# Masked attention in a two-layer graph kernel: two heads at a time per block of rows, with shared mask tiles

## The chip, the cores and the metric

The kernel runs on one core of one Trainium2 chip. Times are device microseconds (us) of one execution; three were made. A core has TensorE (PE, matmuls), VectorE (DVE), ScalarE (ACT), GpSimd (POOL) and SyncE (SP), with their own instruction streams, and 16 DMA engines.

## What is computed

Two layers over 4096 nodes with 512 features. Layer 0 is attention with 8 heads of 64, masked by a dense 4096 x 4096 adjacency; layer 1 sums up to 64 neighbours.

```
def _L0_gnn_ref(x1, x2, v, adj):
    q = x1.reshape(n, HEAD_SIZE, -1).transpose(1, 0, 2) * SCALE
    k = x2.reshape(n, HEAD_SIZE, -1).transpose(1, 0, 2)
    vv = v.reshape(n, HEAD_SIZE, -1).transpose(1, 0, 2)
    scores = jnp.einsum('hnd,hmd->hnm', q, k)
    scores = jnp.where(adj > 0, scores, NEG_FILL)
    attn = jax.nn.softmax(scores, axis=-1)
    out = jnp.einsum('hnm,hmd->hnd', attn, vv)
    return out.transpose(1, 0, 2).reshape(n, -1)
...
h = jnp.maximum(_layernorm(x, axis=-1), 0.0)
x = x + _L0_gnn_ref(h, L0_gnn_x2, L0_gnn_v, adj)
h = jnp.maximum(_layernorm(x, axis=-1), 0.0)
x = x + _L1_gnn_ref(h, adj, ...)    # first 64 neighbours: mean, linear, leaky relu
```

## The kernel before

Four stages follow each other. `attention_inputs` normalises x, transposes it into queries (q_scr in DRAM), splits the first head's keys on GpSimd into two parts held in k_st, and converts the first adjacency tiles. `attention` is three quarters of the time. `linear` and `neighbours` are layer 1.

In `attention` a step is one head and 256 rows (two blocks of 128); there are 8 x 16 = 128 steps, and two steps are a pair: 64 pairs p, 8 to a head. A step has 16 slots, a pair 32: slot i writes scores of 128 rows by 512 keys (L414, ps), two slots a piece of 1024. VectorE adds the mask to a piece and takes its maximum (L741, prx or prt; cmax), and after four pieces reduces to nmax (L498): at the end of slots 7, 15, 23 and 31 of a pair. ScalarE takes the exponential (L537). The second half of the keys is transposed by TensorE (L435) to pt_sb; the first half is transposed in 32 x 32 blocks by VectorE (L505), at slots 11, 13, 19 and 21 of its step, and its blocks are brought to their partitions by DMAs of SP (`move_quadrants`, L594: ptx from prx, 8 DMAs of 128 KB after the transpose of slot 19, 8 more after that of slot 21). The products with the values (PV, L452 and L455) come in four bursts; the first, at slot 35 of the step (that is slot 3 of the step after next), waits for all 16 moves. Each engine's stream is written out slot by slot, so the lags at the top of the file set the order.

The mask tile of 128 rows is 1 MB of bf16. In the first 8 pairs, four tiles (`mask0` to `mask3`) serve a pair. GpSimd loads the adjacency with a cast (`MaskSteps.load`, L152) into two buffers that lie in `weights`, when VectorE has converted the tile before; VectorE converts it (L159) in two halves, and SP stores each half to mask_scr (L166). From pair 8 on, SP loads each mask tile for the next pair as soon as its last reader is done (L573, waiting on s_msk through `passed`, L77). Keys and values of one head are resident. At a head change GpSimd loads the four quarters of k_st (L713), each when the last step of the head has read it, and of v_st (L722); during a head it splits the next head's keys, an eighth per pair (`split_part`, L667 to L676, to k_scr), and splits each step's queries (`queries`, L656 and L658, q_st). SP, GpSimd and the others take their instructions strictly in order: a wait holds up everything behind it.

## Time and profile before

| | us |
|---|---|
| median of the runs | 3652.62 |
| lowest, highest | 3637.47, 3653.6 |
| profiled execution | 3647.88 |
| its span | 3646.3 |
| attention, first score matmul to last nmax | 119.7 to 2797.4 |

The profile is of one execution. "Busy" counts instructions that compute; a wait is put to what released it. A DMA share is the mean busy share of the 16 DMA engines; it can pass 1 a little. DMA queue q1 has what SP issues, q0 what GpSimd issues; the last number of an issue row is the median time from issue to landing. In a timeline a row begins with start and duration in us, and what stands in brackets is the idle time before it and its releaser. PEclk is the granted clock of TensorE as a share of full speed.

### The profile page before, as it was taken

To read this page: it belongs to the slowest core of one execution; us is meant where nothing else is said; L and a number is where in the kernel's file an instruction comes from. 1 tells how busy PE (TensorE), PEld (TensorE's weight loads), DVE (VectorE), ACT (ScalarE), POOL (GpSimd) and SP (SyncE) were. 2 spreads that over 40 slices of the span, in tenths; PEclk is the share of its full clock that TensorE was granted. 3 is DMA by queue.
4 is the path that set the end of the run, shared out by engine and by line. 5 is a ranking of instruction groups with operands and counts; after the bars stand their busy time and mean duration, and the time that the engine had idled before them with its cause. 6 is when DMAs were issued, how large, how long until landed. Compare 5 with 4: busy or idle time off the path is not lost. (4 is left out here: it accounts for less than half of the span.)

```text
span 3646.3 us, 68064 instructions
## 1 busy us (share of the span) xinstructions
PE 3376.3 (93%) x20736; PEld 2320.2 (64%) x20736; DVE 2637.1 (72%) x3960; ACT 2154.0 (59%) x3892; POOL 417.2 (11%) x654
## 2 busy tenths in 40 slices
PE   1688889998999999899999999998999898999999
PEld 1455556666666666666666666666666343777777
DVE  3567667776776777677767767776775666999996
ACT  2455556776776677677667766776776222444443
POOL 2111111111111111111111111110000000000000
PEclk9789999999999999999999999999999999999999
DMA  8999998888888888888988888888885432222221
GB/s 220 246 264 256 268 276 237 242 237 233 240 241 236 237 240 242 236 235 239 247 236 230 239 235 249 231 244 228 226 222 148 113 115 91 80 87 103 86 104 52
DMA packets 274094, 746.60 MB, mean 205 GB/s; under 512 B 84176, under 2 KB 125136, under 8 KB 236752
## 3 DMA queue, kind: packets, MB, share of 16 engines
q1 hardware_dynamic: 249216, 657.12, 63.3%
q0 software_dynamic: 24320, 84.95, 10.1%
q10 hardware_dynamic: 464, 3.15, 0.3%
q8 instruction: 75, 1.23, 0.1%
q14 instruction: 19, 0.16, 0.0%
HBM read 428.34 MB, written 81.79 MB: 140 GB/s over the span
## 5 line engine op out<-in xcount | busy, mean ns | idle before, releaser
L414 PE MATMUL ps<-k_st,q_st 128*128 128x512 f32 x4096 | 1362.8, 435 | 110.8 <-issue 39.4
L546 ACT ACTIVATE pt_sb<-pt 128x512 f32<-128x512 f32 x1024 | 606.9, 593 | 883.1 <-PE pt L435 882.8
L452 PE MATMUL po<-ptx,v_st 128*64 128x256 f32 x4096 | 1007.4, 389 | 36.2 <-DMA ptx<-prx 31.1
L455 PE MATMUL po<-pt_sb,v_st 128*64 128x256 f32 x4096 | 1007.4, 389 | 0.0
L741 DVE CUSTOM_DVE_ANT_0 prx<-ps,mask 128x1024 f32<-128x1024 f32 x512 | 627.2, 1225 | 402.8 <-PE ps L414 370.0
L414 PEld LDWEIGHTS ps<-k_st,q_st 128*128 128x128 f32 x4096 | 667.4, 193 | 361.7 <-issue 179.1
L741 DVE CUSTOM_DVE_ANT_0 prt<-ps,mask 128x1024 f32<-128x1024 f32 x512 | 617.4, 1206 | 289.7 <-PE ps L414 278.6
L452 PEld LDWEIGHTS po<-ptx,v_st 128*64 128x64 f32 x4096 | 524.7, 138 | 450.2 <-issue 226.3
L505 DVE STREAM_TRANSPOSE prx<-prx 128x1024 f32<-128x1024 f32 x512 | 634.9, 1240 | 2.4 <-ACT prx L537 2.4
L435 PE MATMUL pt<-ident,prt 128*128 128x128 f32 x4096 | 623.7, 276 | 0.0
L537 ACT ACTIVATE prx<-prx,nmax 128x1024 f32<-128x1024 f32 x512 | 586.7, 1146 | 17.5 <-DVE nmax L498 17.5
L435 PEld LDWEIGHTS pt<-ident,prt 128*128 128x128 f32 x4096 | 513.6, 143 | 127.9 <-issue 5.6
L537 ACT ACTIVATE prt<-prt,nmax 128x1024 f32<-128x1024 f32 x512 | 588.0, 1148 | 0.0
L455 PEld LDWEIGHTS po<-pt_sb,v_st 128*64 128x64 f32 x4096 | 524.8, 138 | 0.0
L1135 PE MATMUL p_o<-y_hi,keep_t 128*128 128x512 f32 x1024 | 412.8, 403 | 0.3 <-ACT keep_t L1099 0.3
L1135 PE MATMUL p_o<-y_lo,keep_t 128*128 128x512 f32 x1024 | 401.5, 392 | 0.0
L1099 ACT ACTIVATE keep_t<-p_k 128x1024 fp32r<-128x1024 bf16 x128 | 131.5, 1027 | 282.0 <-PE p_k L1124 281.9
L1056 DVE TENSOR_TENSOR_SCAN seen<-edge 128x4096 bf16<-128x4096 bf16 x32 | 278.1, 8692 | 19.4 <-ACT edge L771 11.6
L958 PE MATMUL pl<-weights,ht 128*128 128x512 f32 x512 | 228.7, 600 | 0.0
L656 POOL CAST q_st<-q_raw 128x256 fp32r<-128x256 f32 x128 | 51.9, 405 | 1531.8 <-DMA q_raw<-q_scr 1208.9
L1135 PEld LDWEIGHTS p_o<-y_hi,keep_t 128*128 128x128 f32 x1024 | 193.4, 189 | 38.6 <-ACT keep_t L1099 0.5
L1135 PEld LDWEIGHTS p_o<-y_lo,keep_t 128*128 128x128 f32 x1024 | 193.3, 189 | 37.8
(80 smaller groups left out, 2039.2 us busy)
## 6 DMA issues: line engine op xcount, KB each, us to landing
ptx<-prx SPq DMA_DIRECT2D x2048, 128.0 KB, 2.7
mask<-mask_scr SPq DMA_DIRECT2D x225, 1024.0 KB, 5.6
weights<-in_adj POOLq DMA_DIRECT2D x32, 1024.0 KB, 11.5
mask_scr<-mask SPq DMA_DIRECT2D x64, 512.0 KB, 11.8
weights<-mask_scr SPq DMA_DIRECT2D x31, 1024.0 KB, 5.2
q_raw<-q_scr SPq DMA_DIRECT2D x256, 64.0 KB, 4.8
k_raw<-in_x2t POOLq DMA_DIRECT2D x112, 128.0 KB, 3.8
k_scr<-k_part POOLq DMA_DIRECT2D x56, 256.0 KB, 4.3
```

Source lines behind the costliest of these rows:

```text
L414: last = pe.matmul(ps[:, i // 2 % 2, i % 2 * CW:(i % 2 + 1) * CW], q_st[:, a, half, b * P:(b + 1) * P], c.k_st[:, ck * CW:(ck + 1) * CW], ...
L435: last = pe.matmul(pt[:, g % 2, m, b * P:(b + 1) * P], prt[a][:, b, key:key + P], c.ident[:, :], is_transpose=True, start=True, stop=True)
L452: pe.matmul(po[0:DH, a, 0:ROWS], c.v_st[:, 2 * BK * w + m, :], ptx[:, a, :, :, 32 * x:32 * x + 32].rearrange("p r b n -> p b r n"), start= ...
L455: last = pe.matmul(po[DH:P, a, 0:ROWS], c.v_st[:, 2 * BK * w + BK + m, :], pt_sb[:, (GPB * w + m // TG) % TRING, m % TG, :], start=x == 0, ...
L505: dve.transpose(probabilities(a, b, piece), probabilities(a, b, piece)).then_inc(s_xt, 1)
L537: act.activation(probabilities(a, b, piece), probabilities(a, b, piece), ACT.Exp, bias=nmax[:, a, b:b + 1], accum_out=rsum[:, a, b, piece: ...
L546: act.activation(pt_sb[:, g % TRING], pt[:, g % 2], ACT.Copy).then_inc(s_pt, 1)
L741: return dve.tensor_tensor_reduce(out=out, in0=scores, in1=mask, scale=1.0, scalar=LOWEST, op0=ALU.add, op1=ALU.max, accum_out=top)
L958: last = pe.matmul(dst[:, b, :], ht[:, b, k, :], weights[:, n, k, :], start=k == 0, stop=k == KB - 1)
L1056: dve.tensor_tensor_scan(seen[:, :], edge[b][:, :], edge[b][:, :], 0.0, ALU.add, ALU.max)\
L1099: act.activation(keep_t[:, g % 2], p_k[:, g % 2], ACT.Copy).then_inc(s_kt, 1)
L1135: last = pe.matmul(p_o[:, i, :], keep_t[:, g % 2, m, :], y[:, G * g + m, :], start=(g == 0 and m == 0 and s == 0), stop=(g == NG - 1 and m ...
```

## The change

A pass is now two heads over all rows: 16 pairs (PPS) to a pass, 4 passes. Step 0 of a pair is the first head of the pass, step 1 the second, on the same 256 rows. So a pair needs two mask tiles instead of four; each is filled by halves (quarter k of a pair is tile k // 2, half k % 2). k_st, v_st and the first stage's k_raw hold two heads. The adjacency comes by halves into four buffers; 16 pairs convert instead of 8, each for the next pair, at slots 21, 25, 29 and 33. SP and GpSimd have new orders. Keys of a new pass are loaded per head in the last pair of the pass before, values in the first pair of the new one. The biases, formerly loaded with the weights, are loaded at the start of `linear`, where att comes in two DMAs per tile.

```diff
-MPP = 2 * RB
-PRE_MASKS = MPP - 1
-MASK_PAIRS = NB // MPP
+PPS = NB // RB
+PASSES = PAIRS // PPS
+HALF = N // 2
+ADJS = 4
...
-    k_scr = nc.dram_tensor("k_scr", (H - 1, P, N), FR).ap()
+    k_scr = nc.dram_tensor("k_scr", (H - 2, P, N), FR).ap()
...
-    c.k_st = sb("k_st", [P, N], FR)
-    c.v_st = sb("v_st", [P, NB, DH], F32)
-    c.mask = [sb(f"mask{k}", [P, N], BF16) for k in range(MPP)]
-    c.adj_raw = weights[:, :, :, :].bitcast(BF16).rearrange("p b k c -> p b (k c)")
+    c.k_st = sb("k_st", [P, 2, N], FR)
+    c.v_st = sb("v_st", [P, 2, NB, DH], F32)
...
-        self.s_adj = [sem(f"s_adj{b}") for b in range(2)]
+        self.s_adj = [sem(f"s_adj{r}") for r in range(ADJS)]
         self.s_conv = sem("s_conv")
-        self.s_mask = [[sem(f"s_mask{k}{b}") for b in range(2)] for k in range(MPP)]
-    def load(self, pool, adj, t, k):
-        pool.dma_start(self.c.adj_raw[:, k % 2, :], adj[bass.ds(t * P, P), :]).then_inc(self.s_adj[k % 2], 16)
-    def convert(self, dve, p, k, b):
-        cols = slice(b * (N // 2), (b + 1) * (N // 2))
-        dve.wait_ge(self.s_adj[k % 2], 16 * (MPP // 2 * p + k // 2 + 1))
-        ge(dve, self.s_mask[k % MPP][b], 16 * (p + k // MPP))
-        dve.tensor_scalar(self.c.mask[k % MPP][:, cols], self.c.adj_raw[:, k % 2, cols], 0, NEG,
+        self.s_mask = [[sem(f"s_mask{b}{h}") for h in range(2)] for b in range(RB)]
+    def load(self, pool, adj, p, k):
+        b, h = divmod(k, 2)
+        pool.dma_start(self.c.adj_raw[:, k, :], adj[bass.ds((RB * p + b) * P, P), h * HALF:(h + 1) * HALF])\
+            .then_inc(self.s_adj[k], 16)
+    def convert(self, dve, p, k):
+        b, h = divmod(k, 2)
+        dve.wait_ge(self.s_adj[k], 16 * p + 16)
+        ge(dve, self.s_mask[b][h], 16 * p)
+        dve.tensor_scalar(self.c.mask[b][:, h * HALF:(h + 1) * HALF], self.c.adj_raw[:, k, :], 0, NEG,
                           ALU.is_le, ALU.mult).then_inc(self.s_conv, 1)
 
...
+            def load_head(e):
+                for g in range(LK):
+                    cols = slice(g * N // LK, (g + 1) * N // LK)
+                    for half in range(2):
+                        act.dma_start(k_raw[half * DH:(half + 1) * DH, e, cols], x2t[e * DH:(e + 1) * DH, cols])\
+                            .then_inc(s_k0[e][g], 16)
+                act.dma_start(c.v_st[:, e], v[e]).then_inc(s_v0, 16)
+            load_head(0)
             act.wait_ge(s_var, 1)
             act.activation(std, var, ACT.Sqrt).then_inc(s_std, 1)
+            load_head(1)
...
+            def first_keys(e):
+                for q in range(KC):
+                    n = KC * e + q
+                    if q % (KC // LK) == 0:
+                        pool.wait_ge(s_k0[e][q * LK // KC], 32)
+                    if n > 0:
+                        pool.wait_ge(c.s_ksplit, n)
+                    cols = slice(q * KW, (q + 1) * KW)
+                    split_keys(pool, c, c.k_st[:, e, cols], k_raw[:, e, cols], n)
+            first_keys(0)
+            for k in range(ADJS):
+                masks.load(pool, adj, 0, k)
+            first_keys(1)
+            pool.wait_ge(s_v0, 32)
+            for k in range(ADJS - 1):
+                pool.wait_ge(masks.s_conv, k + 1)
+                masks.load(pool, adj, 1, k)
...
-                    if head is not None and second and q == -2:
-                        for g in range(KL // BURSTS * w, KL // BURSTS * (w + 1)):
-                            pe.wait_ge(s_v[g], 16 * head)
+                    if turn is not None and second and q >= -2:
...
+                                         c.k_st[:, a, ck * CW:(ck + 1) * CW], start=half == 0, stop=half == 1)
...
+                    if a == 0 and piece % 2 == 0 and converting:
+                        dve.wait_ge(masks.s_conv, ADJS * p + 2 * b + piece // 2 + 1)
+                    if a == 0 and piece % 2 == 0 and not converting:
+                        dve.wait_ge(s_mld[b][piece // 2], 16 * (p - PPS) + 16)
...
-                k = PRE_MASKS + i // 8
-                if converting and i % 4 == 1 and (not isinstance(p, int) or MPP * p + k < NB):
-                    if not isinstance(p, int) or MPP * p + k >= MPP:
-                        dve.wait_ge(s_msk, PIECES * (MPP * (p - 1) + k + 1))
-                    masks.convert(dve, p, k, i // 4 % 2)
+                for k in range(ADJS):
+                    later = i - CPS - CPB // 2 * k - 5
+                    if converting and later == 0 and (not isinstance(p, int) or p + 1 < PPS):
+                        dve.wait_ge(s_msk, CPS * p + CPB + 2 * k + 2)
+                        masks.convert(dve, p + 1, k)
+                    if converting and later == -SLOTS:
+                        ge(dve, s_msk, CPS * p - CPB + 2 * k + 2)
+                        masks.convert(dve, p, k)
...
+            def load_mask(p, k):
+                b, h = divmod(k, 2)
+                sp.wait_ge(s_msk, CPS * p + CPB + 2 * k + 2)
+                if isinstance(p, int):
+                    sp.wait_ge(masks.s_mask[b][h], 16 * PPS)
+                passed(sp, s_sp_passed)
+                t = RB * ((p + 1) & (PPS - 1)) + b
+                sp.dma_start(mask[b][:, h * HALF:(h + 1) * HALF],
+                             mask_scr[bass.ds(t, 1), :, h * HALF:(h + 1) * HALF].rearrange("o p n -> (o p) n"))\
+                    .then_inc(s_mld[b][h], 16)
...
-            def ahead(p, converting=False, prefetch=True):
-                for a in range(2):
-                    s = 2 * p + a
-                    for b in range(RB):
-                        k = RB * a + b
-                        if converting and (not isinstance(p, int) or MPP * p + PRE_MASKS + k < NB):
-                            t = MPP * p + PRE_MASKS + k
-                            for hf in range(2):
-                                masks.store(sp, mask_scr, t, hf, (PRE_MASKS + k) % MPP)
-                        if not converting and prefetch:
-                            sp.wait_ge(s_msk, CPB * s + PIECES * (b + 1))
-                            if isinstance(p, int):
-                                for hf in range(2):
-                                    sp.wait_ge(masks.s_mask[k][hf], 16 * MASK_PAIRS)
-                            passed(sp, s_sp_passed)
-                            load_mask(k, MPP * ((p + 1) & (SPH // 2 - 1)) + k)
-                        if b == 0 and (not isinstance(s, int) or s >= BEHIND):
-                            store((a - BEHIND) % 2, s - BEHIND)
-                    if prefetch:
-                        sp.wait_ge(s_qs, s + 1)
-                        load_q(a, s + 2)
+            def ahead(p, converting=False, loading=True, prefetch=True):
+                def next_mask(k):
+                    if converting and (not isinstance(p, int) or p + 1 < PPS):
+                        masks.store(sp, mask_scr, p + 1, k)
+                    if not converting and loading:
+                        load_mask(p, k)
+                last = ADJS - 1
+                if converting:
+                    masks.store(sp, mask_scr, p, last)
+                if not isinstance(p, int) or p > 0:
                     for piece in range(XPIECES):
-                        move_quadrants(p, a, piece)
+                        move_quadrants(p - 1, 1, piece)
+                if prefetch:
+                    sp.wait_ge(s_qs, 2 * p + 1)
+                    load_q(0, 2 * p + 2)
+                if not isinstance(p, int) or p > 1:
+                    store(p - 2, 1)
+                next_mask(0)
+                move_quadrants(p, 0, 0)
+                next_mask(1)
+                move_quadrants(p, 0, 1)
+                if prefetch:
+                    sp.wait_ge(s_qs, 2 * p + 2)
+                    load_q(1, 2 * p + 3)
+                if not isinstance(p, int) or p > 0:
+                    store(p - 1, 0)
+                next_mask(2)
+                if not converting:
+                    next_mask(3)
...
+            def adjacency(p, k):
+                pool.wait_ge(masks.s_conv, ADJS * (p - 1) + k + 1)
+                passed(pool, s_pool_passed)
+                masks.load(pool, adj, p, k)
+            def next_keys(p, turn, e):
+                w = N // KL
+                for g in range(KL):
+                    pool.wait_ge(s_qk, SLOTS * p + CPS * e + CPB + CPL * (g + 1))
+                    passed(pool, s_pool_passed)
+                    pool.dma_start(c.k_st[:, e, g * w:(g + 1) * w],
+                                   k_scr[bass.ds(2 * turn + e, 1), :, g * w:(g + 1) * w].rearrange("o p n -> (o p) n"))\
+                        .then_inc(s_k[e][g], 16)
+            def next_values(p, turn, e):
+                w = NB // KL
+                for g in range(KL):
+                    pool.wait_ge(s_pv, 2 * BURSTS * p - 2 * BURSTS + BURSTS * e + g + 1)
+                    passed(pool, s_pool_passed)
+                    pool.dma_start(c.v_st[:, e, g * w:(g + 1) * w],
+                                   v[bass.ds(2 * turn + e, 1), :, g * w:(g + 1) * w].rearrange("o p t c -> (o p) t c"))\
+                        .then_inc(s_v[e][g], 16)
+            def prepare(p, part=None, adjacencies=0, keys=None, values=None):
+                if values is not None:
+                    next_values(p, values, 0)
+                if adjacencies > 0:
+                    adjacency(p + 1, ADJS - 1)
+                if part is not None:
+                    split_part(p, *part)
+                if keys is not None:
+                    next_keys(p, keys, 0)
+                queries(0, 2 * p + 2)
+                for k in range(adjacencies - 1):
+                    adjacency(p + 2, k)
+                if values is not None:
+                    next_values(p, values, 1)
+                if keys is not None:
+                    next_keys(p, keys, 1)
+                queries(1, 2 * p + 3)
...
+            prepare(0, (0, 0), ADJS)
+            with pool.Fori(1, KC) as p:
+                prepare(p, (0, p), ADJS)
+            with pool.Fori(KC, PPS - 2) as p:
+                prepare(p, (1, p - KC), ADJS)
+            prepare(PPS - 2, (1, KC - 2), 1)
+            prepare(PPS - 1, (1, KC - 1), keys=0)
+            with pool.Fori(1, PASSES - 1) as g:
+                prepare(PPS * g, (2 * g, 0), values=g)
+                with pool.Fori(1, KC) as j:
+                    prepare(PPS * g + j, (2 * g, j))
+                with pool.Fori(0, KC - 1) as j:
+                    prepare(PPS * g + KC + j, (2 * g + 1, j))
+                prepare(PPS * g + PPS - 1, (2 * g + 1, KC - 1), keys=g)
+            prepare(PPS * (PASSES - 1), values=PASSES - 1)
+            with pool.Fori(PPS * (PASSES - 1) + 1, PAIRS - 1) as p:
+                prepare(p)
...
+    biases = ctx.enter_context(nc.sbuf_tensor("biases", [P, 2, D], F32))
...
+                for e in range(2):
+                    sp.dma_start(att[:, k, :, e, :],
+                                 att_rows[e, bass.ds(j, 1), b].rearrange("o p g d -> (o p) g d")).then_inc(s_ald[k], 16)
...
+            for n, src in enumerate((bnb, bline)):
+                sp.dma_start(biases[:, n, :], src).then_inc(s_bias, 16)
...
+            dve.wait_ge(s_bias, 32)
```

Two places, of the engines that the steps below speak of. First SP in pair 1, where masks are still being stored (ptx<-prx0 are the moves of step 0, prx1 those of step 1, mask_scr<-mask the stores). Before:

```order
L578 DMA q_raw<-q_scr 64x256 x2
L594 DMA ptx<-prx0 32x1024 x16
L166 DMA mask_scr<-mask1 128x2048 x2
L583 DMA att_scr<-att_sb 128x128
L166 DMA mask_scr<-mask2 128x2048 x2
L578 DMA q_raw<-q_scr 64x256 x2
L594 DMA ptx<-prx1 32x1024 x16
```

After:

```order
L599 DMA q_raw<-q_scr 64x256 x2
L167 DMA mask_scr<-mask0 128x2048
L617 DMA ptx<-prx0 32x1024 x8
L167 DMA mask_scr<-mask0 128x2048
L617 DMA ptx<-prx0 32x1024 x8
L599 DMA q_raw<-q_scr 64x256 x2
L606 DMA att_scr<-att_sb 128x128
L167 DMA mask_scr<-mask1 128x2048
```

The 16 moves of a step went in one run after its queries; now the moves of step 0 stand in two runs of 8, each behind a store of a quarter of the next pair's masks, and that store waits for VectorE to convert the quarter. The moves of step 1 stand at the head of the next pair.

Second GpSimd at the first change of keys (k_raw, k_part and k_scr are the split of an eighth of a head's keys, q_st the queries, k_st and v_st the resident keys and values). Before, end of head 0:

```order
L667 DMA k_raw<-in_x2t 64x512 x2
L136 CAST k_part<-k_raw 128x512
L138 TENSOR_TENSOR k_part<-k_raw,k_part 64x512
L674 DMA k_scr<-k_part 128x512
L656 CAST q_st<-q_raw 128x256
L658 TENSOR_TENSOR q_st<-q_raw,q_st 128x256
L713 DMA k_st<-k_scr 128x1024 x4
L656 CAST q_st<-q_raw 128x256
L658 TENSOR_TENSOR q_st<-q_raw,q_st 128x256
L722 DMA v_st<-in_v 128x512 x4
```

After, end of the first pass:

```order
L697 DMA k_raw<-in_x2t 64x512 x2
L135 CAST k_part<-k_raw 128x512
L137 TENSOR_TENSOR k_part<-k_raw,k_part 64x512
L704 DMA k_scr<-k_part 128x512
L721 DMA k_st<-k_scr 128x1024 x4
L686 CAST q_st<-q_raw 128x256
L688 TENSOR_TENSOR q_st<-q_raw,q_st 128x256
L721 DMA k_st<-k_scr 128x1024 x4
L686 CAST q_st<-q_raw 128x256
L688 TENSOR_TENSOR q_st<-q_raw,q_st 128x256
```

The four key loads of a head are now eight: four ahead of the queries of the next pair's step 0, four ahead of those of step 1, and no value load stands in this pair.

## Rows read from the trace of the kernel before

**Rows 1.** Page part 1: busy us, share of the span and instructions by engine.

```profile
PE 3376.3 (93%) x20736; PEld 2320.2 (64%) x20736; DVE 2637.1 (72%) x3960; ACT 2154.0 (59%) x3892; POOL 417.2 (11%) x654
```

**Rows 2.** Stretches: each engine's busy time, TensorE clock, DMA share, GB/s.

```profile
154.00:509.00 355.00, 297.46 (x1836) 198.62 (x1836) 238.17 (x389) 196.33 (x374) 59.65 (x93) 0.91 1.02 268
1256.00:1491.00 235.00, 234.76 (x1583) 161.65 (x1581) 177.68 (x287) 168.57 (x324) 36.77 (x58) 1.00 0.87 239
```

**Rows 3.** Nmax reductions in three stretches: count, ns, first and last start.

```profile
L498 DVE TENSOR_REDUCE nmax<-cmax x29: 156/157/159, 154.2 to 509.0; 128x1 f32<-128x4 f32 x29
...
L498 DVE TENSOR_REDUCE nmax<-cmax x25: 157/157/158, 1256.0 to 1491.3; 128x1 f32<-128x4 f32 x25
...
L498 DVE TENSOR_REDUCE nmax<-cmax x225: 156/157/158, 509.0 to 2797.4; 128x1 f32<-128x4 f32 x113
```

**Rows 4.** DMA queues and issues, 206 to 465 us: packets, MB, share; landing.

```profile
q1 hardware_dynamic: 16430, 43.80, 56.1%
...
q0 software_dynamic: 4114, 23.87, 45.4%
...
ptx<-prx SPq DMA_DIRECT2D x160, 128.0 KB, 6.1
...
weights<-in_adj POOLq DMA_DIRECT2D x20, 1024.0 KB, 11.6
```

**Rows 5.** Waits, 154 to 509: us, times, longest; an SP and a TensorE row.

```profile
DVE mask L159 <- DMA weights<-in_adj: 41.1, 10, 6.2
...
PE po L452 <- DMA ptx<-prx: 28.8, 6, 5.5
...
PE ps L414 <- DVE cmax L741: 23.9, 7, 5.1
...
294.36 12.01 SPq L594 DMA_DIRECT2D ptx<-prx  x16
...
316.35 0.68 PE L452 MATMUL po<-ptx,v_st 128*64 128x256 f32 x1 [5.46 <-DMA ptx<-prx]
```

**Rows 6.** Timeline of GpSimd and TensorE at a head change.

```profile
1489.60 0.53 POOL L713 DMA_DIRECT2D k_st<-k_scr  x1 [0.84 <-PE ps L414]
...
1497.40 1.22 PE L414 MATMUL ps<-k_st,q_st 128*128 128x512 f32 x2 [6.64 <-issue]
```

**Rows 7.** DMA queues and issues, 1256 to 1491 us.

```profile
q1 hardware_dynamic: 16116, 51.69, 79.5%
...
q0 software_dynamic: 1850, 4.41, 7.7%
...
ptx<-prx SPq DMA_DIRECT2D x192, 128.0 KB, 2.5
k_st<-k_scr POOLq DMA_DIRECT2D x4, 512.0 KB, 10.0
```

**Rows 8.** DMA queues and issues of one pair with one mask load.

```profile
q1 hardware_dynamic: 2315, 5.79, 59.9%
...
mask<-mask_scr SPq DMA_DIRECT2D x1, 1024.0 KB, 5.5
```

**Rows 9.** Timeline of a steady pair: start, duration, engine, line.

```profile
1319.98 10.17 SPq L594 DMA_DIRECT2D ptx<-prx  x16
...
1322.39 1.24 DVE L505 STREAM_TRANSPOSE prx<-prx 128x1024 f32<-128x1024 f32 x1
...
1324.79 0.16 DVE L498 TENSOR_REDUCE nmax<-cmax 128x1 f32<-128x4 f32 x1
...
1336.76 0.43 PE L452 MATMUL po<-ptx,v_st 128*64 128x256 f32 x1
```

**Rows 10.** Timeline of ScalarE in the first stage, VectorE at linear's start.

```profile
0.99 3.27 ACTq L255 DMA_DIRECT2D k_raw<-in_x2t  x4
...
59.16 1.52 ACT L262 ACTIVATE hd<-xs,ln 128x512 f32<-128x512 f32 x2 [1.76 <-DVE ln L243]
...
2829.20 0.69 DVE L877 TENSOR_TENSOR x<-x,att 128x512 f32<-128x512 f32 x1 [23.80 <-DMA att<-att_scr]
```

More of the change, by code:

```diff
@@ L197, in attention_inputs @@
     LK = 2
-    s_k0 = [sem(f"s_k0{g}") for g in range(LK)]
+    s_k0 = [[sem(f"s_k0{e}{g}") for g in range(LK)] for e in range(2)]
     s_v0 = sem("s_v0")
@@ L244, in _ @@
             for t in range(1, NB, 2):
-                m = (t - 3) // 4
-                if t % 4 == 3 and m < 2 * PRE_MASKS:
-                    masks.convert(dve, 0, m // 2, m % 2)
+                if t % 8 == 7 and t // 8 < ADJS - 1:
+                    masks.convert(dve, 0, t // 8)
                 copied(dve, t)
@@ L401, in _, with slot @@
         def _(pe):
-            def slot(p, i, head=None, second=False):
+            def slot(p, i, turn=None, second=False):
                 n, a, k, there = score(p, i)
@@ L525, in _ @@
             for i in range(SLOTS):
-                slot(MASK_PAIRS - 1, i, converting=True)
-            with dve.Fori(MASK_PAIRS, PAIRS) as p:
+                slot(PPS - 1, i, converting=True)
+            with dve.Fori(PPS, PAIRS) as p:
                 for i in range(SLOTS):
@@ L635, in _ @@
-            sp.wait_ge(masks.s_conv, 2 * NB)
+            masks.store(sp, mask_scr, PPS - 1, ADJS - 1)
+            sp.wait_ge(masks.s_conv, ADJS * PPS)
             for src, dst in layer_1:
                 sp.dma_start(dst, src).then_inc(s_layer_1, 16)
-            ahead(MASK_PAIRS - 1)
-            with sp.Fori(MASK_PAIRS, PAIRS - 1) as p:
+            ahead(PPS - 1)
+            with sp.Fori(PPS, PAIRS - 1) as p:
                 ahead(p)
-            ahead(PAIRS - 1, prefetch=False)
-            for s in range(STEPS - BEHIND, STEPS):
-                store(s % 2, s)
+            ahead(PAIRS - 1, loading=False, prefetch=False)
@@ L644, in _ @@
+            for piece in range(XPIECES):
+                move_quadrants(PAIRS - 1, 1, piece)
+            store(PAIRS - 2, 1)
+            for a in range(2):
+                store(PAIRS - 1, a)
             for a in range(2):
@@ L806, in linear @@
     s_st = [sem(f"st{b}") for b in range(R)]
+    s_bias = sem("bias")
+    b_line = biases[:, 1, :]
     AHEAD = 2
```

170 lines of the change are left out of this document (47 added, 123 removed).

## The prediction

> **What bounds the kernel now.** Read first how busy the engines are. TensorE is busy 93% of the span, so only its idle and slowed time can be won [rows 1]. Read next when it is lost. In the windows [rows 2] TensorE is busy 234.76 of 235 us at full clock late in the attention, but 297.46 of 355 us at 0.91 in its first pairs of steps. One nmax reduction ends each block of 128 rows, four make a pair, so their first and last starts give pair times [rows 3]:
> - steady: 25 reductions, 6 pairs, 1256.0 to 1491.3: 39.2 us a pair. The slot (a 32nd of a pair, one 512-column chunk of scores) is 1.23 us.
> - converting, with adjacency loads: 7 pairs, 154.2 to 509.0: 354.8 us, where 7 x 39.24 = 274.7. Lost: 80.1 us.
> - the rest, 56 pairs with 7 head changes, 509.0 to 2797.4: 2288.4 us against 56 x 39.24 = 2197.4. Lost: 91.0 us, 13.0 a head change.
>
> So 171 us lie above the steady pace, and the change touches both parts.
>
> **Why the converting pairs lose time.** Over five of them the queues of SP and GpSimd fill 56.1% and 45.4% of the 16 DMA engines [rows 4]: of 259 us and per pair 29.1 + 23.5 = 52.6 us of engine time, more than a steady pair lasts. TensorE then waits for ptx (28.8 us, six times, once a pair) and for VectorE (23.9 us, seven times), which itself waits 41.1 us for adjacency [rows 5]. [...]
>
> **Why a head change costs 13 us.** The last quarter of the next head's keys is issued at 1489.60, when its last reader is done, and lands some 10 us later; TensorE, done at about 1490.8, starts again at 1497.40 [rows 6].
>
> **Part 1: head changes.** The change runs 16 pairs per two heads, step a of a pair being head a, so there are 3 key changes. Keys of head 0 are free after slots 9 to 15 of the last pair of a pass and wanted at slot 32; those of head 1 free at 26 to 32, wanted at 48. That is 17 slots, 20.8 us, against some 10 us to land: the cover is twice the load. GpSimd has a split of keys ahead of the first load; even if that held the load back to slot 20 it would land in time (10.0 us is 8 slots [rows 7]). I price a change at 1 us (bounds 0 and, as now, 13). At the pass boundary 15 to 16 two weight loads of 1 MB stand ahead of moves that are wanted at slot 19: 2 us. Removed 91.0, added 5.
>
> **Part 2: what each converting pair needs of the DMA.** One pair, 2758 to 2797, has 32 moves but one mask load: 59.9% of 39 us = 23.4 us [rows 8]. A steady pair with four has 79.5% x 235 / 6 = 31.1 [rows 7]. So a 1 MB mask load is 2.6, and moves with queries and results 20.7. The stores of four mask tiles are then 29.1 - 20.7 = 8.4 (1.05 per half); the adjacency 23.5 less some 3.0 for keys (7.7% x 235 / 6, [rows 7]) = 20.5 (2.6 per half). The change halves masks and adjacency per pair and doubles the converting pairs: 20.7 + 4.2 + 10.3 + 3.0 = 38.2 us. That fits below 39.2. Adjacency for a tile is now requested 32 slots ahead of its conversion (39 us against a landing of 11.6 [rows 4]), so the waits of VectorE for it, and with them those of TensorE for VectorE, go. VectorE has 4 conversions a pair instead of 8, 0.69 us each: no load there.
>
> **Part 3: the moves are put behind a conversion.** This is what I find decisive. SP issues in order. For step 0 of a pair it now has: store of the next pair's mask quarter 0, 8 moves, store of quarter 1, 8 moves. The quarter is converted at slot 21, behind the transpose; the moves could go at slot 19. In the steady pair the 16 moves start at 1319.98, the slot-21 transpose starts at 1322.39 and takes 1.24, and the PV burst that needs all 16 moves (slot 35) starts at 1336.76 [rows 9]. With the conversion (0.69) and a store ahead (0.45) they start at 1324.8 at the earliest. 12.0 us are left of the 16.8.
> What the chain from the first move to the last landing takes: issue alone is 10.14 for 16 [rows 9] and landing 2.5 [rows 7], with two stores some 13.6 to 14.5. That is the lower bound: a wait of about 2.4. In the converting pairs of before the moves started at 294.36 and TensorE, after 5.46 us idle, at 316.35 [rows 5]: 22.0 us. After the change the engines have in this stretch: 16 moves, half of 20.7 less queries and results, 9.3; two stores 2.1; the adjacency halves requested by the conversions at slots 21 and 25, 5.2, and at 29, 2.6; with some 1.3 us of latency, 17.9 without the last one, 20.5 with it. Wait: 5.9 to 8.5. I take 6.5, near the lower of the two, since the third half comes at slot 29 when half of the second 8 moves is through.
> A wait costs more than itself (1.39 above; a head change has 6.64 idle [rows 6] and costs 13.0): 6.5 x 1.38 = 9.0 us a pair. Fifteen pairs (0 to 14) convert for the next: 135 us. Removed 80.1, added 135, bounds 15 x 2.4 = 36 and 15 x 8.5 x 1.41 = 180.
> [...]
>
> **Part 4: steady pairs.** SP now waits for mask halves at slots 19, 23, 27, 31. The half at 23 follows the first 8 moves, whose issue ends at 1325.1, when slot 23 is done too (third block of the pair, 1324.8 by the pair time): the second 8 go on with 0.4 us lost. Four half loads instead of four whole ones take 5.2 of the 10.4 us. The last moves land by about 1334 against 1336.76. TensorE was the bound and stays it: nothing won, nothing lost. If that cover of 2 to 3 us went, each microsecond costs 48.
>
> **Part 5: ends.** Start: ScalarE issues five more DMAs (four took 3.27 us [rows 10], so some 4) between the square root and the first normalised tile, where it waited 1.76 us: 2.3 us, with the DMA time of the 3 MB taken as hidden: 2.5. End: VectorE waits for the biases, two loads queued behind the first inputs, where it already waits 23.80 us for att [rows 10]: 3 us. Bounds for both together 0 and 10. The att load in two halves has the same pieces and hides behind a PE-bound stage.
>
> **Sum**, against the profiled execution's 3647.9 (its span is 3646.3, and it lies 4.7 under the median of the runs, inside their spread of 16): 3647.9 - 91.0 + 5 - 80.1 + 135 + 2.5 + 3 = 3622.
>
> **Rivals.**
> A, forecast: wait of 4.5 to 8 in 15 pairs, 3580 to 3648; point 3622. Chance 0.5.
> B, the wait is small: the adjacency hardly delays the moves since the engines are only 38.2 of 39.2 us loaded; wait 1.2 to 4.5, 15 x 1.2 to 15 x 6.2: 3505 to 3580. For it: landing of 2.5 us without contention. Against it: the conversions themselves request the adjacency in just this stretch. Chance 0.2.
> C, slower: the same chain, and the move comes too late by more than it does for A. The conversion part passes 166 us (what the rest wins) when a pair loses over 10.7, a wait of 7.7; with all three halves served first and the clock down after each wait, 12 us a pair: 3487 + 180 = 3667 (3487 is the sum without the 135). For it: the 22.0 us chain that the trace shows, less 12.0 available, would be a wait of 10 (3487 + 15 x 14 = 3697). Against it: a part of that chain was a backlog of whole stores and whole adjacency tiles. Chance 0.23.
> D, the steady pairs wait too: cover of 2 to 3 us gone, 1 us in 48 pairs on top of A: 3670. The mask half ahead of the second 8 moves speaks for it, the lighter queue against. Chance 0.04.
> E, the resident keys don't help because the key loads collide with the moves: 3 changes at 13 instead of 1, 3658. Chance 0.03.
>
> **How the numbers follow.** Likeliest is A, 3622. About 0.5% (18 us) is what a measurement of this kernel can tell from no change. Faster by more needs under 3630: B, and nearly two thirds of A, 0.54. Within 0.5% (3630 to 3666): the rest of A, a third of C, E: 0.28. Slower: most of C, D: 0.18. The range leaves out the lower half of B and the top of C: 3545 to 3690.
>
> **What would show it.** Steps: (1) no TensorE wait for k_st at the three changes, the pair times there within 2 us of 39.2; (2) no VectorE wait for adjacency and no score wait on cmax in the converting pairs, DMA share below 1; (3) in each of 15 pairs one wait of the first PV matmul for ptx, 6.5 us, behind moves that start some 4.8 us later, pair time 48; (4) 39.2 in the steady pairs. Wrong would be a wait under 4 or over 9, or waits in steady pairs.

## The result, and the profile after

| | before | after |
|---|---|---|
| median of the runs, us | 3649.43 (3637.47 to 3653.6, 4 runs) | 3724.04 (3716.71 to 3727.89, 4 runs) |
| profiled execution, us | 3647.9 | 3723.1 |
| its span, us | 3646.3 | 3721.6 |
| data moved, MB | 746.60 | 607.62 |

The changed kernel takes 1.021 of the time before (95% interval 1.0185 to 1.0232): 2.1% slower, where 3622 us was predicted and 3690 was the upper end. It moves 19% fewer bytes, and TensorE has the same work to do as before [rows 1].

The page of the changed kernel: busy time by engine, two groups of TensorE (busy us, mean ns of one, idle ahead of them, what ended it), one queue, and the bytes of main memory.

```profile
PE 3377.8 (91%) x20736; PEld 2318.8 (62%) x20736; DVE 2636.6 (71%) x3960; ACT 2151.7 (58%) x3892; POOL 415.5 (11%) x654
...
L426 PE MATMUL ps<-k_st,q_st 128*128 128x512 f32 x4096 | 1347.6, 431 | 33.5 <-issue 15.9
L463 PE MATMUL po<-ptx,v_st 128*64 128x256 f32 x4096 | 1024.7, 394 | 187.6 <-DMA ptx<-prx 162.1
...
q1 hardware_dynamic: 245120, 522.90, 55.7%
...
HBM read 292.03 MB, written 79.69 MB: 100 GB/s over the span
```

Most of TensorE's loss stands in one row: 162.1 us of idle time of the first PV matmuls, ended by the moves prx to ptx. The page of the kernel before has 31.1 us there.

The nmax reductions in three stretches, as in [rows 3] (count, ns, first and last start); four starts make a pair, and 57 bound 14 pairs.

```profile
L509 DVE TENSOR_REDUCE nmax<-cmax x57: 156/157/159, 146.6 to 863.1; 128x1 f32<-128x4 f32 x57
...
L509 DVE TENSOR_REDUCE nmax<-cmax x13: 156/157/158, 863.1 to 1003.6; 128x1 f32<-128x4 f32 x13
...
L509 DVE TENSOR_REDUCE nmax<-cmax x57: 156/157/158, 1655.9 to 2214.7; 128x1 f32<-128x4 f32 x57
```

- Converting pairs: 716.5 / 14 = 51.2 us each. Against 39.2 that is 12.0 us lost, 14 times.
- The next three (pairs 15 to 17), in which the first pass gives way to the second: 140.5 us, 22.8 more than three steady pairs.
- Fourteen steady pairs: 558.8 / 14 = 39.9, where before had 39.2. All 42 steady pairs together lose 29 us.
- The two pairs at each of the other changes of keys, read the same way, take 94.8 and 95.5 us: 16.4 and 17.1 above two steady ones.

These sum to 167 + 23 + 29 + 33 = 252 us above the pace of 39.2; before had 172. The difference is 80. All that lies ahead of the first of these rows became 8 us shorter (154.2 to 146.6) and all behind the attention 3 us longer, which gives the 75 us between the spans. No run separated what made the start shorter.

The converting pairs: stretches with the busy time of each engine, then TensorE's clock, the DMA share and GB/s. The first is the stretch of [rows 4], the others are pieces of one pair.

```profile
206.00:465.00 259.00, 208.13 (x1320) 141.21 (x1320) 160.27 (x260) 140.47 (x270) 39.92 (x65) 0.90 0.76 182
...
590.00:596.00 6.00, 6.00 (x46) 4.27 (x44) 4.56 (x7) 4.50 (x11) 0.00 (x0) 1.00 0.00 0
596.00:602.00 6.00, 6.00 (x41) 3.90 (x38) 5.33 (x12) 4.07 (x8) 1.10 (x2) 1.00 0.59 154
602.00:608.00 6.00, 6.00 (x41) 4.33 (x40) 5.25 (x8) 3.87 (x8) 0.53 (x1) 1.00 1.08 243
608.00:614.00 6.00, 1.17 (x8) 0.65 (x6) 1.84 (x3) 3.08 (x7) 0.00 (x0) 0.98 1.09 282
614.00:619.00 5.00, 0.61 (x4) 0.43 (x6) 0.57 (x1) 0.00 (x0) 0.33 (x1) 0.50 1.06 287
619.00:626.00 7.00, 7.00 (x36) 4.80 (x32) 2.68 (x4) 1.47 (x2) 2.43 (x5) 0.64 0.78 170
```

The DMA share fell to 0.76, 38.9 us of engine time a pair, as forecast (38.2). But a share is a mean: the engines carry nothing from 590 to 596, when all that SP has left waits for conversions (12.8 us idle ahead of the store at 596.7), and are full from 602 to 619, while TensorE runs dry. Its clock, 1.00 up to 608 and 0.98 in the 6 us in which the wait begins, is 0.50 in the next 5 us and 0.64 in the 7 us behind.

The waits from 154 to 780 us (us, times, longest), whose counterpart is [rows 5]; the 12 of TensorE are 9.4 us on the mean:

```profile
DVE prx L777 <- DMA ptx<-prx: 117.4, 25, 7.4
...
PE po L463 <- DMA ptx<-prx: 112.8, 12, 10.4
```

No row has VectorE waiting for adjacency or a score matmul for cmax any more; VectorE now waits behind the same moves, for a prx buffer to come free.

The same pair in its timelines: SP, GpSimd, VectorE and TensorE, start and duration, and in brackets what the engine had waited for.

```profile
596.74 0.33 SPq L167 DMA_DIRECT2D mask_scr<-mask  x1
597.36 5.50 SPq L617 DMA_DIRECT2D ptx<-prx  x8
603.12 0.38 SPq L167 DMA_DIRECT2D mask_scr<-mask  x1
603.69 5.43 SPq L617 DMA_DIRECT2D ptx<-prx  x8
...
597.31 0.57 POOL L152 DMA_DIRECT2D weights<-in_adj  x1 [9.08 <-DVE mask L160]
600.94 0.53 POOL L152 DMA_DIRECT2D weights<-in_adj  x1 [3.06 <-DVE mask L160]
607.00 0.53 POOL L152 DMA_DIRECT2D weights<-in_adj  x1 [5.53 <-DVE mask L160]
...
594.74 1.24 DVE L516 STREAM_TRANSPOSE prx<-prx 128x1024 f32<-128x1024 f32 x1
595.90 0.65 DVE L160 TENSOR_SCALAR mask<-weights 128x2048 bf16<-128x2048 bf16 x1
...
618.39 0.68 PE L463 MATMUL po<-ptx,v_st 128*64 128x256 f32 x1 [9.22 <-DMA ptx<-prx]
```

Transpose, conversion, store, moves: the first move starts 2.6 us behind the start of the slot-21 transpose, where it led it by 2.4 in a steady pair before [rows 9]. Three adjacency halves are issued at 597, 601 and 607, in the very stretch of the moves. From the first move to the end of TensorE's wait it is 21.0 us; the prediction's terms were 17.9 to 20.5.

### The profile page after: what moved, and what is told of

Its sections match the earlier page's. It is cut to its first block and busy times, and to the rows that moved or that the text cites. A ratio compares the mean times of both kernels' runs of the same rounds, so it can differ in the third digit from the quotient of the medians.

```text
span 3721.6 us, 68022 instructions
## 1 busy us (share of the span) xinstructions
PE 3377.8 (91%) x20736; PEld 2318.8 (62%) x20736; DVE 2636.6 (71%) x3960; ACT 2151.7 (58%) x3892; POOL 415.5 (11%) x654
## 2 busy tenths in 40 slices
DMA packets 272220, 607.62 MB, mean 163 GB/s; under 512 B 84256, under 2 KB 125216, under 8 KB 267296
## 5 line engine op out<-in xcount | busy, mean ns | idle before, releaser
L426 PE MATMUL ps<-k_st,q_st 128*128 128x512 f32 x4096 | 1347.6, 431 | 33.5 <-issue 15.9
L463 PE MATMUL po<-ptx,v_st 128*64 128x256 f32 x4096 | 1024.7, 394 | 187.6 <-DMA ptx<-prx 162.1
L466 PE MATMUL po<-pt_sb,v_st 128*64 128x256 f32 x4096 | 1025.1, 395 | 0.0
L463 PEld LDWEIGHTS po<-ptx,v_st 128*64 128x64 f32 x4096 | 530.9, 139 | 607.0 <-issue 364.7
L447 PE MATMUL pt<-ident,prt 128*128 128x128 f32 x4096 | 616.0, 273 | 0.0
L686 POOL CAST q_st<-q_raw 128x256 fp32r<-128x256 f32 x128 | 50.7, 396 | 1726.4 <-DMA q_raw<-q_scr 1636.9
```

What stands on the lines that cost most here:

```text
L426: last = pe.matmul(ps[:, i // 2 % 2, i % 2 * CW:(i % 2 + 1) * CW], q_st[:, a, half, b * P:(b + 1) * P], c.k_st[:, a, ck * CW:(ck + 1) * CW ...
L447: last = pe.matmul(pt[:, g % 2, m, b * P:(b + 1) * P], prt[a][:, b, key:key + P], c.ident[:, :], is_transpose=True, start=True, stop=True)
L463: pe.matmul(po[0:DH, a, 0:ROWS], c.v_st[:, a, 2 * BK * w + m, :], ptx[:, a, :, :, 32 * x:32 * x + 32].rearrange("p r b n -> p b r n"), sta ...
L466: last = pe.matmul(po[DH:P, a, 0:ROWS], c.v_st[:, a, 2 * BK * w + BK + m, :], pt_sb[:, (GPB * w + m // TG) % TRING, m % TG, :], start=x == ...
```

## Experiments

Pair times below are read like those above: the mean of the first 14 intervals between pairs (51.2 in the changed kernel), and of the 42 steady ones (39.9). A run without an interval is a single execution; the kernel before, run beside it, took 3640 to 3648 us.

**The order on SP against the traffic.** First the order alone, in the changed kernel's converting pairs:

```diff
+                if converting:
+                    for piece in range(XPIECES):
+                        move_quadrants(p, 0, piece)
                 next_mask(0)
-                move_quadrants(p, 0, 0)
+                if not converting: move_quadrants(p, 0, 0)
                 next_mask(1)
-                move_quadrants(p, 0, 1)
+                if not converting: move_quadrants(p, 0, 1)
```

> The changed kernel, but in the converting pairs SP issues all 16 moves of step 0 ahead of the stores of mask quarters 0 and 1; nothing else is altered. Theory 1 (the moves are late because they stand behind a conversion): they start some 4 to 5 us sooner, the wait of the first PV matmul for ptx falls from 9.3 to about 4.5 us, and the converting pairs from 51.2 to some 45 us. Rival (the DMA work of the stretch alone sets when the last move lands): the moves start sooner and land when they did, pairs stay at 50 to 51 us.

3588.03 us, 136 less than the changed kernel; the pairs take 42.1, better than the 45 expected. TensorE still waits for ptx nine times in the stretch of [rows 4], but at most 2.2 us. Then the other side alone: GpSimd asks for its three adjacency halves behind the queries of step 1, SP's order untouched.

```diff
-                for k in range(adjacencies - 1): adjacency(p + 2, k)
                 ...
                 queries(1, 2 * p + 3)
+                for k in range(adjacencies - 1): adjacency(p + 2, k)
```

> The changed kernel, but GpSimd requests the three adjacency halves that it requested at slots 21, 25 and 29 only after the queries of step 1, at the end of the pair. Theory 1b (adjacency served beside the moves takes up to 7.8 us of the chain): the wait for ptx falls from 9.3 to 2 to 4 us and the converting pairs from 51.2 to 42 to 45 us. Rival (issue order alone): the wait and the pairs stay as they are, since SP's order is the same.

3666.22 us, pairs of 47.9, where 42 to 45 were expected: it saves 58 us, less than half of what the order saves. Waits for ptx now come twice a pair, eleven in the stretch of [rows 4] with 32.0 us in all, at most 4.6: the late halves lie beside the moves of step 1 (four issued from 341.7 to 344.2, the moves from 342.4 on, a wait of 3.9 at 363.5). Two better tests of the traffic followed. One brings 64 of 2048 columns of each adjacency half and keeps every instruction in its place (it leaves out most of the adjacency, so most rows get a wrong mask):

```diff
-                masks.load(pool, adj, p, k)
+                b, h = divmod(k, 2)
+                pool.dma_start(c.adj_raw[:, k, 0:64], adj[bass.ds((RB * p + b) * P, P), h * HALF:h * HALF + 64])\
+                    .then_inc(masks.s_adj[k], 16)
```

> The changed kernel with its order of SP, but each adjacency load of GpSimd in the attention stage brings 64 columns of its half instead of 2048 (the masks of most rows are then made of what lay in the buffers, so that part of the input is left out). What remains of the wait for ptx is the order's alone. If the late start of the moves is the main cause and the adjacency adds what its work takes: the wait falls from 9.3 to 2 to 4 us, pairs from 51.2 to 42 to 44. If the adjacency adds little: wait over 6, pairs over 46. If it is all of it: no wait, pairs at 39.2.

The other moves whole halves to where the moves don't run, right behind the split of keys:

```diff
-                if adjacencies > 0: adjacency(p + 1, ADJS - 1)
                 if part is not None: split_part(p, *part)
+                for k in range(ADJS - adjacencies, ADJS): adjacency(p + 1, k)
                 ...
-                for k in range(adjacencies - 1): adjacency(p + 2, k)
```

> The changed kernel with nothing altered but the adjacency requests, which follow the split of keys in slots 11 to 19 of a pair, away from the moves of step 0; the late order of SP stays. If adjacency and order add up, the pairs lie where the run with hardly any adjacency has them, within 1 us. If the requests cost elsewhere (moves of step 1, conversions that wait), they lie above.

They gave 3592.65 and 3578.17 us, pairs of 42.2 and 41.4. The stretch of the first windows row above, in the kernel with the moves first:

```profile
206.00:465.00 259.00, 245.63 (x1625) 169.40 (x1624) 196.83 (x320) 174.67 (x336) 49.91 (x81) 0.99 0.92 222
```

with little adjacency (that stretch, and TensorE's wait in it: us, times, longest):

```profile
206.00:465.00 259.00, 244.87 (x1624) 168.32 (x1624) 196.74 (x319) 171.87 (x331) 48.96 (x80) 0.99 0.67 172
...
PE po L463 <- DMA ptx<-prx: 14.1, 6, 2.8
```

and with the adjacency behind the split:

```profile
206.00:465.00 259.00, 248.11 (x1671) 170.91 (x1671) 201.74 (x326) 177.98 (x344) 49.93 (x83) 1.00 0.93 224
```

So the 12 us a pair has two causes that act together, late moves and adjacency beside them. Taking away either one saves 9 to 10 us of it. Order alone costs about 3 us a pair (little adjacency, order as it was), adjacency alone about 3 (moves first, adjacency as it was), and the other 6 stand there only when both do. The mean load of the engines does not decide it: the shares of 0.92 and 0.93 go with TensorE 95 and 96% busy, the 0.76 of the changed kernel with 80%.

**Was it late moves in the kernel before, too?** Its moves of step 0 put behind the stores of the tile converted at slots 17 and 21 (the diff in words where code is long):

```diff
                         for b in range(RB): k = RB * a + b
-                            store of tile k, both halves
+                            the same for k = 0, 1 and 3 only
                         load_q(a, s + 2)
+                        if a == 0 and converting: store of tile 2, both halves
                         move_quadrants(p, a, piece)
```

> The kernel before, with one thing taken over from the change: in the converting pairs SP issues the moves of step 0 behind the stores of a mask tile that is converted at slots 17 and 21, instead of ahead of them. Theory 1: the moves start some 5 us later, the wait for ptx grows by that, converting pairs from 50.7 to 55 to 58 us, the time by 30 to 50 us. Rival (the queues are saturated anyway, 52.6 us of engine time a pair, and set the pace): pairs stay at 51 to 52, the time within 10 us.

3648.63 us, the time of before, but two effects cancel in it. TensorE's waits in the stretch of [rows 5], here:

```profile
PE po L452 <- DMA ptx<-prx: 57.9, 11, 9.1
...
PE ps L414 <- DVE cmax L745: 4.3, 5, 1.2
```

The wait for ptx doubled (28.8 to 57.9) and that for VectorE fell (23.9 to 4.3). The first seven intervals between pairs are 52.0 us on the mean against 50.7 before, where 55 to 58 were expected: 9 us in all. The 56 pairs behind them took 9 us less, because at two changes of keys a wait of TensorE is missing that stands at the others; that is luck and has nothing to do with the moves (see the changes of keys below). So where the DMA engines are full for the whole pair (share 1.02 before, 0.99 here), late moves mostly changed which wait is seen and cost 1.3 us a pair; in the changed kernel putting them right saved 9. The price of an order in the old kernel does not give its price in the new one.

**Steady pairs.** All pairs with the 16 moves ahead of the mask loads:

```diff
+                for piece in range(XPIECES): move_quadrants(p, 0, piece)
                 next_mask(0)
-                move_quadrants(p, 0, 0)
                 next_mask(1)
-                move_quadrants(p, 0, 1)
```

> The changed kernel, but in all pairs, converting or not, SP issues the 16 moves of step 0 ahead of what it does with mask quarters 0 and 1. Theory 3 (the half pace lost in the steady pairs, 39.8 us on the mean instead of 39.2, is the mask half between the two runs of moves): steady pairs at 39.2, some 20 to 25 us less than with the moves first in the converting pairs alone (3588), so about 3565. Rival (it comes of the mask loads as such, smaller packets on a busy queue): steady pairs stay at 39.6 to 39.9 and the time at 3588.

3547.54 us. The nmax row of 14 steady pairs:

```profile
L509 DVE TENSOR_REDUCE nmax<-cmax x57: 156/157/158, 1504.2 to 2053.2; 128x1 f32<-128x4 f32 x57
```

549.0 / 14 = 39.2, the pace of before. The 0.7 us a pair came from the mask halves ahead of the two runs of moves. The changes of keys gained too: 11.6 and 13.1 us above the steady pace at pairs 32 and 48, where the changed kernel has 16.4 and 17.1.

**The changes of keys.** One loop body of TensorE instead of three code blocks for the pairs behind the first pass (waits by the pair's number instead of by constants), in the changed kernel and in the one before:

```diff
-            with pe.Fori(1, PASSES) as g:
-                for i in range(SLOTS): slot(PPS * g, i, turn=g)
-                for i in range(SLOTS): slot(PPS * g + 1, i, turn=g, second=True)
-                with pe.Fori(2, PPS) as j:
-                    for i in range(SLOTS): slot(PPS * g + j, i)
+            for i in range(SLOTS): slot(PPS, i, turn=1)
+            with pe.Fori(PPS + 1, PAIRS) as p:
+                for i in range(SLOTS): slot(p, i, looped=True)
```

> The changed kernel, but TensorE's program runs pairs 17 to 63 in one loop body, whose waits for keys and values are made in every pair, instead of going back to a body of its own at each pass. Theory 2 (a change of pass costs the reloading of TensorE's program): the changes at pairs 32 and 48 cost under 2 us each instead of 16 to 17, the one at 16, whose code is new in any case, stays near 16; the time falls by some 30 us. Rival (keys or values land late): all three changes stay at 16 us.

> The kernel before, with the same alteration of TensorE's program: one loop body for pairs 9 to 63. The step of the prediction (a head change costs the landing of the last keys, 13.0 us): changes 2 to 7 stay at 12 to 13 us, and the time stays. Theory 2 (it is program loading, keys are no issue): they fall under 2 us, the time by some 70 us. Both at once, overlapping: an idle time of some 7 us for the keys stays and only the second wait of 3 us goes, some 8 to 10 us a change, the time falls by 20 to 30 us.

3708.26 us is 16 us under the changed kernel's median, 3621.09 us is 19 under the kernel before beside it (3639.98). Since both kernels spread by 11 to 16 us, the pair times say more. In the kernel before, the last six of the seven changes cost 12.8 us each above the steady pace, with one body 7.8: neither the 12 to 13 of the key theory nor the under 2 of the program theory. In the changed kernel the changes at pairs 32 and 48 cost 12.2 and 9.1 us instead of 16.4 and 17.1, where under 2 was expected; the first change, which enters new code in any case, kept its cost (22.8 and 22.4 us). TensorE's waits over five changes of keys (1150 to 2560 us), kernel before:

```profile
PE ps L414 <- issue: 32.8, 5, 6.9
...
PE ps L414 <- POOL q_st L658: 14.5, 5, 3.0
```

and the same with one body:

```profile
PE ps L416 <- POOL q_st L660: 15.1, 5, 3.1
PE ps L416 <- DMA k_st<-k_scr: 11.6, 11, 1.5
```

The idle time of 6.6 us (mean of five) at each change, ended by nothing that the profile shows, is gone with the code blocks. What is left for the keys is 11.6 us in eleven waits over five changes, 2.3 us a change. The wait for q_st, 2.9 us a change, stays: GpSimd splits the queries of step 1 behind the four value loads, as the kernel before shows at the change at pair 32:

```profile
1539.11 0.54 POOL L722 DMA_DIRECT2D v_st<-in_v  x1 [4.28 <-PE po L455]
1540.00 0.40 POOL L656 CAST q_st<-q_raw 128x256 fp32r<-128x256 f32 x1 [0.36 <-issue]
...
1541.33 0.73 PE L414 MATMUL ps<-k_st,q_st 128*128 128x512 f32 x2 [2.96 <-POOL q_st L658]
```

The kernel before with late moves has the code blocks, and yet two of its last six changes (at pairs 16 and 48) go without the idle time and wait for keys instead (620 to 2800 us):

```profile
PE ps L414 <- issue: 28.0, 4, 7.4
...
PE ps L414 <- DMA k_st<-k_scr: 4.8, 4, 1.5
```

The page counts the packets of the instruction queue q8: 75 before, with six such waits over the whole attention, 57 here, with four, 39 in the changed kernel, with two, and 19 with one body in either kernel, with none at the last six changes of the one and the last two of the other. They meet the waits in time, too. The queues read by stretch give one packet of q8 in each of the six waits of the kernel before (1491 to 1498, for one, where TensorE stands idle from 1490.8 to 1497.4), one in each of the four here, and none where the two are missing (845 to 860 and 2150 to 2165). With one body in the kernel before, q8 carries nothing from 620 to 2760 us, and nothing in the one wait that is left to "issue" ahead of a score matmul either (10.8 us, at the first change, up to 519.2). So the wait goes with TensorE's blocks of code, and a packet of the instruction queue comes with each. That this packet brings the instructions TensorE stands still for is the author's reading; no row names it as the releaser, and the other packets lie outside these waits. Why the wait is missing at two changes is open. The changed kernel has the same wait at its key changes, with one packet in each (1561 to 1569 and 2215 to 2223):

```profile
1568.46 1.21 PE L426 MATMUL ps<-k_st,q_st 128*128 128x512 f32 x2 [7.85 <-issue]
...
1594.87 0.40 PE L463 MATMUL po<-ptx,v_st 128*64 128x256 f32 x1 [1.74 <-DMA ptx<-prx]
...
1617.53 0.68 PE L463 MATMUL po<-ptx,v_st 128*64 128x256 f32 x1 [2.98 <-issue]
```

and with one body two long waits for moves stand there, beside the four key loads (issued 1548 to 1555) and four value loads (1596 to 1602):

```profile
1563.20 0.66 PE L467 MATMUL po<-ptx,v_st 128*64 128x256 f32 x1 [4.94 <-DMA ptx<-prx]
...
1608.25 0.69 PE L467 MATMUL po<-ptx,v_st 128*64 128x256 f32 x1 [4.08 <-DMA ptx<-prx]
```

**Putting them together.** Moves first in all pairs, adjacency behind the queries and one body:

> The changed kernel with all three alterations: moves of step 0 ahead of the mask quarters in all pairs, adjacency halves requested at the end of the pair, one loop body for TensorE's pairs 17 to 63. If the causes add up: converting pairs 40 us, steady 39.2, changes of pass 6 to 11 us each, 3540 to 3560 in all. If the adjacency, now beside the moves of step 1, costs there what it saved beside those of step 0, the converting pairs stay at 41.9 and the time at 3565 to 3580.

3574.39 us, 0.9802 of before (0.9789 to 0.9815). Pairs of 44.9, worse than with the moves first alone (42.3 in the kernel that has them first in all pairs): once the moves of step 0 are early, the late adjacency only disturbs those of step 1 (halves issued from 375.4 to 378.1, these moves from 379.6 on, a wait of 3.8 at 399.8), for which TensorE now waits once a pair (25.2 us in six waits, in the stretch of [rows 4]). Without that part:

> The changed kernel with the moves of step 0 first in all pairs and one loop body for TensorE's pairs 17 to 63; the adjacency requested where the change has it. If program loading is what the one body takes away, the changes at pairs 32 and 48 fall from 11.5 and 13.1 us to 5 to 6 each and the rest stays (converting pairs 42.1, steady 39.2): 3547.5 less 13, some 3535. If the gain of the one body was a chance of that trace, 3548.

3537.68 us, 0.969 (0.9677 to 0.9704), 3 us above what was expected. The changes at pairs 32 and 48 fall from 11.6 and 13.1 to 3.9 and 5.3 us, so the one body is worth 8 us a change once the moves are first. With the adjacency behind the split as well:

> The same with GpSimd requesting the four adjacency halves of the next pair's masks right after its split of keys, in slots 11 to 19, where neither step's moves are under way. If the 2.9 us over the steady pace that the converting pairs still have is contention of adjacency and moves: pairs at 39.5 to 40.5, some 25 to 35 us less than the run beside it. Rival (the halves land too late for their conversions at slots 21 and 25, since they take 8 to 12 us): VectorE waits for adjacency, pairs at 42 or more, no gain.

**3503.32 us**, 0.9595 of before (0.9582 to 0.9608), the fastest of all: 4.0% under the kernel before and 221 us under the changed one. Its busy times, its PV group and the stretch of the converting pairs:

```profile
PE 3331.3 (95%) x20736; PEld 2293.5 (66%) x20736; DVE 2634.4 (75%) x3960; ACT 2151.5 (61%) x3892; POOL 415.6 (12%) x654
...
L467 PE MATMUL po<-ptx,v_st 128*64 128x256 f32 x4096 | 996.4, 386 | 21.6 <-DMA ptx<-prx 18.0
...
206.00:465.00 259.00, 257.12 (x1730) 177.25 (x1728) 209.25 (x340) 184.13 (x353) 50.84 (x84) 1.00 0.98 233
```

Converting pairs take 39.6 and steady ones 39.2; the waits for moves fell from 162.1 to 18.0 us. The DMA share is 0.98, more than in the changed kernel, and TensorE is busy 257.12 of 259 us. What is left lies at the changes: 13.8 us over pairs 15 and 16, at the first one, 5.1 and 6.2 at the other two.

## Why the prediction was wrong

**Part 1, head changes: wrong.** It read the wait of 6.64 us [rows 6] as the landing of the keys and gave a change 1 us once these were covered. The row said "issue", not k_st. With one body in the kernel before that wait goes though the keys are loaded as late as ever, and the keys cost 2.3 us a change. So most of what resident keys were to win was not there to be won by them. A part of the 13.0 us that the prediction did not name is the wait for q_st, 2.96 us at this change, in step 1; with it a change has two waits, 9.6 us of idle time, so it is no evidence that 6.64 us of idle time cost 13.0. The change did away with that wait and cut seven changes to three, but they cost 23, 16 and 17 us, 56 in all, where 5, and 9 for the wait of pair 15 within the first, were forecast. The last two are explained by two things: with one body alone they cost 12 and 9 us, with the moves first alone 12 and 13, with both 4 and 5. That the remaining waits for moves come of the key and value loads beside them is read from the rows above; no run took these loads away. The first change, where SP and GpSimd leave the converting loop too, stays open: it costs 13.8 us even in the best kernel.

**Part 2: right.** 38.9 us of DMA time a pair against 38.2, no VectorE wait for adjacency in the converting pairs and none of TensorE for cmax, against 41.1 and 23.9 us [rows 5]. But "fits below 39.2" was an average, and said nothing of when.

**Part 3, moves behind a conversion: mechanism right, size too small.** One wait a pair for ptx, behind moves started 5.0 us later (4.8 forecast). The wait was 9.2 us in the pair shown, not the 6.5 taken nor the upper bound of 8.5, and the pair lost 12.0 us, not 9.0: 167 us for the 14 pairs against 126. That is the price of rival C. The factor on the wait was a little high, 1.38 against the 12.0 / 9.4 = 1.28 that the converting pairs showed. It stands for the 80.1 us that the first pairs lost over 57.8 us of waits, the two of [rows 5] and a third of 5.1 that the prediction does not name; no run shows such a factor by itself. The 1.3 us of latency in the chain had no row behind it, and no run shows it by itself: the measured chain is 21.0 us as a whole. Two choices made the forecast small. The chain was taken near its lower end, on the guess that the third adjacency half came too late to matter; it was issued at 607.0, 11 us ahead of the end. And the direct evidence, a chain of 22.0 us in the old trace, was set aside as a backlog; 21.0 us was measured.
What adjacency beside them does to the moves was measured: with halves issued at 597, 601 and 607 and moves from 597 on, the moves of the stretch of [rows 4] landed after 6.5 us (median), with little adjacency after 3.6 and with the adjacency behind the split after 3.4, and these pairs lose 2 to 3 us instead of 12. With the moves first and the adjacency as it was they landed after 6.2, and the pairs lost 2.9.

**Part 4, steady pairs: wrong by 0.7 us a pair.** The mask half between the runs was priced at 0.4 us of SP time inside a cover of 2 to 3. It cost 29 us over 42 pairs (rival D had 1 us in 48), and moves first gave it back. Which part of it is issue and which is sharing the engines was not separated.

**Part 5, ends:** the start gave 8 us instead of costing 2.5; the end cost 3 as forecast.

In sum: converting pairs 41 us more than forecast, changes 42, steady pairs 29, ends 10 less: 102 us, the distance from 3622 to 3724. The forecast was on the wrong side of no change because C, D and E, with chances of 0.23, 0.04 and 0.03, were priced as alternatives, but act in different pairs and add up. C came at its price (12 us a pair), D at 0.7 us a pair instead of 1, and E in size (56 us for three changes, where it had 39), though moves that collide with the loads are only a part of it. C's first bound also holds a slip: what the rest of the sum wins is 161 us, not 166; its 10.7 us a pair is right.

## What to carry to other kernels

A DMA share below 1 does not say that a transfer is in time: here it was 0.76, with waits for moves of 9.4 us on the mean. Put the transfers that the bound engine waits for at the head of their queue, and let those for later use be requested in a stretch without them; here these two reorderings and one loop body turned a 2.1% loss into a 4.0% gain with the same bytes. When a wait row ends in "issue", don't give it to the nearest DMA: look at whether the engine enters another block of code there, as it did in the six waits of 6.4 to 6.9 us of the kernel before. And price rivals that live in different stages as terms that add.

## What the runs showed of the hardware

- Where TensorE entered another code block at a change of keys it stood idle 6.4 to 6.9 us (6 of the last 6 changes in the kernel before), 6.7 to 7.4 (4 of 6 with late moves there) and 7.9 and 8.0 (the last two of the changed kernel), all put to "issue"; a packet of the instruction queue lies in each of these waits. Its packets over the whole execution were 75, 57, 39 and 19 for six, four, two and no such waits. One body for pairs 9 to 63 saved 19 us before, although every pair then has more waits to pass; steady pairs kept 39.2.
- TensorE's clock, granted at 1.00 from 590 to 608 in a converting pair, was 0.50 from 614 to 619, late in a wait of 9.2 us (609.2 to 618.4), and 0.64 over the 7 us behind. The 14 converting pairs, whose waits for moves are 9.4 us on the mean, lost 12.0 us each.
- Less traffic was not faster in itself: 607.62 MB gave 3724 us and, in another order and with one body (607.29 MB), 3503 us.
